# A scan's units taken two at a time: block-wise state, a carry over 128 rows, and the causal mask written by TensorE

**Profile.** One profiled execution on the slowest core, in us unless ns is written; L12 is line 12 of the kernel. 1 busy time (PEld: TensorE's weight loads), 2 busy tenths in 40 slices (PEclk: granted clock), 3 DMA queues, 4 the chain that ended last, 5 costly groups with the idle time before them and its releaser, 6 DMA issues. The chain is left out here.

```text
span 2603.0 us, 30448 instructions; the slowest of 8 cores (2576.6 to 2603.0 us)
## 1 busy us (share of the span) xinstructions
PE 1977.3 (76%) x10278; PEld 816.5 (31%) x10372; DVE 1703.8 (65%) x1400; ACT 1211.9 (47%) x1986; POOL 1492.8 (57%) x755
## 2 busy tenths in 40 slices
PE   6995878888799998856677667665488877767767
PEld 3553444444444443322122121111122222223325
DVE  3683333333321134446798899999999999899994
ACT  3662111111113455747676576665455455445442
POOL 2564333333320000227787788887889888889883
PEclk9996555555579999878888878777689889888888
DMA  3222111111010111256766656666755557775763
GB/s 91 75 59 74 35 35 31 31 31 31 22 34 13 30 37 37 60 128 161 170 168 160 147 159 166 152 160 166 161 147 152 143 131 176 170 166 147 171 158 90
DMA packets 149568, 278.19 MB, mean 107 GB/s; under 512 B 32060, under 2 KB 81320, under 8 KB 149416
## 3 DMA queue, kind: packets, MB, share of 16 engines
q1 hardware_dynamic: 149416, 276.25, 41.9%
HBM read 204.61 MB, written 70.98 MB: 106 GB/s over the span
## 5 line engine op out<-in xcount | busy, mean ns | idle before, releaser
L1897 POOL TENSOR_TENSOR SC<-SC,BRS 128x1024 f32<-128x1024 f32 x384 | 901.2, 2359 | 230.4 <-PE PY L694 113.8
L1748 DVE TENSOR_TENSOR_SCAN SC<-SC,CR,PU 128x1024 f32<-128x1024 f32 x245 | 575.0, 2347 | 75.7 <-ACT SC L1108 42.3
L694 PE MATMUL PU<-PTS,SELB 128*128 128x512 bf16 x594 | 217.8, 444 | 359.5 <-DVE SC L1748 329.0
L1108 ACT ACTIVATE SC<-SC,A 128x1024 f32<-128x1024 f32 x329 | 375.4, 1142 | 130.7 <-DMA SC<-dld 129.3
L1522 DVE TENSOR_TENSOR PU<-PU,BRS 128x1024 f32<-128x1024 f32 x329 | 397.9, 1209 | 39.7 <-PE PU L694 39.2
L1843 POOL TENSOR_TENSOR RB<-RB 128x768 f32<-128x768 f32 x64 | 139.0, 2171 | 337.7 <-ACT RB L1108 337.7
L694 PE MATMUL PY<-SC,CB 128*32 128x256 f32 x3072 | 281.0, 448 | 2.1 <-ACT YS L1108 1.4
L1522 DVE TENSOR_TENSOR PU<-PU,NEGB 128x768 f32<-128x768 f32 x64 | 62.1, 970 | 336.3 <-PE PU L694 336.3
L1108 ACT ACTIVATE RB<-PU 128x1024 f32<-128x1024 f32 (+1 forms) x76 | 74.8, 984 | 368.0 <-DVE PU L1522 363.2
L694 PEld LDWEIGHTS PU<-PTS,SELB 128*128 128x128 bf16 x658 | 52.9, 104 | 545.7 <-issue 538.9
L1748 DVE TENSOR_TENSOR_SCAN SC<-SC,PU 128x1024 f32<-128x1024 f32 x84 | 192.1, 2287 | 36.9 <-ACT SC L1108 26.7
(11 more groups left out here) (292 smaller groups left out, 3225.9 us busy)
## 6 DMA issues: line engine op xcount, KB each, us to landing
SC<-dld SPq DMA_DIRECT2D x192, 512.0 KB, 5.5
BRS<-bcd SPq DMA_DIRECT2D x64, 512.0 KB, 9.5
PTS<-ptd SPq DMA_DIRECT2D x288, 64.0 KB, 4.2
ptd<-RA SPq DMA_DIRECT2D x22, 576.0 KB, 4.4
yd<-YS SPq DMA_DIRECT2D x96, 128.0 KB, 3.8
tkd<-RB SPq DMA_DIRECT2D x32, 230.0 KB, 3.9
RA<-tkd SPq DMA_DIRECT2D x32, 230.0 KB, 2.5
RA<-tkd SPq DMA_DIRECT2D x64, 115.0 KB, 2.6
```

What stands on the lines that cost most here:

```text
L694: return nc.tensor.matmul(out, w, x, start=start, stop=stop, skip_group_check=True)
L1108: return ac.activation(out, in_, f, **kw)
L1748: v.tensor_tensor_scan(h, a, x, 0.0 if first else K.CR[:, gi:gi + 1], MUL, ADD).then_inc(S["s_scan"], 1)
L1897: po.tensor_tensor(K.HC[:, w % NHC, :], K.H[:, w % NH, :], K.BR[:, (w // 24) % NBR, 1, w % 2, :], MUL).then_inc(S["s_mulC"], 1)
```

**Timings so far.**

| | before |
|---|---|
| time, median of three | 2633.8 us (2622.66 to 2638.0) |
| the profiled execution's own time | 2604.74 us |
| its span, slowest core (core 0) | 2603.0 us; the cores 2576.6 to 2603.0 |
| busy, whole span | PE 76%, PEld 31%, DVE 65%, ACT 47%, POOL 57% |
| PE busy, tenths of 40 slices | 6995878888799998856997667665488877767767 |
| granted TensorE clock, tenths of 40 slices | 9996555555579999878888878777689889888888 |

**Reference program.**

```python
# B = 8 images, L = 4096 tokens, K = 2 directions, 6 heads each, P = 64, N = 32
dt = jax.nn.softplus(dt + dt_bias)
da = jnp.exp(dt * A)                       # A = -exp(A_logs), one per head
dtx = dt[..., None] * xh
def step(h, inp):                          # h: heads x 64 x 32
    da_t, dtx_t, B_t, C_t = inp
    h = da_t[..., None, None] * h + dtx_t[..., None] * B_t[:, :, None, :]
    y_t = jnp.einsum('bhpn,bhn->bhp', h, C_t)
    return (h, y_t)
_, ys = jax.lax.scan(step, h0, ...)
```

**Modification.** The 64 units are taken in rounds of two: TensorE does the state sums of the two old units, the carry decays, the masks with log decays and the scores of the two new ones, then the outputs of the two old ones. The causal mask is written by TensorE as a matmul of a bf16 identity with NEGB, and the log decays are added on top of it in PSUM; VectorE's add is gone. The state tile grows from 128 to 384 columns, one 32-row by 64-column block for each head and zeros elsewhere, so that the carry is a matmul over all 128 rows, without the semaphore b_carry between groups of rows. The carry decays come from 4 matmuls of 256 columns over 128 rows, in place of 8 of 128 columns over 32 rows. VectorE's two state updates are of 128x192 in place of 96 or 128 x 64. ScalarE does the Exp before the copy of the scores. The exponentials have 4 buffers in place of 3, the decay rows 2 in place of 3. Parts of the diff that only count semaphores or rename buffers are left out.

```diff
@@ -151,7 +151,19 @@
 
     def layer0(self):
         yield from self.step("b.setup")
-        yield from self.woven(64, "b.fetch", None, "b.prepare", "b.mix", "b.out", "b.add")
+        for u in range(2):
+            yield from self.step("b.fetch", u)
+        for r in range(33):
+            new, old = ((0, 1) if r < 32 else ()), ((-2, -1) if r else ())
+            for name, which, p in (("b.out", old, 0), ("b.prepare", new, 0), ("b.prepare", new, 1), ("b.prepare", new, 2),
+                                   ("b.out", old, 1)):
+                for q in which:
+                    self.steps.append((name, 2 * r + q, p))
+                    yield TURN
+            for q in range(2):
+                for name, u in (("b.mix", 2 * r + q), ("b.add", 2 * r + q - 2), ("b.fetch", 2 * r + q + 2)):
+                    if 0 <= u < 64:
+                        yield from self.step(name, u)
 
     def projection(self):
         yield from self.step("a.begin")
...
@@ -548,12 +564,14 @@
         self.AT = ra(128).rearrange("p (u i) -> p u i", u=64)
         self.DTT = ra(384).rearrange("p (u h) -> p u h", u=64)
         self.SB_, self.SL = (ra(768, 96).bitcast(BF).rearrange("p (a n) -> p a n", a=3) for _ in range(2))
-        self.HS = [[ra(128) for _ in range(2)] for _ in range(2)]
+        self.HS = [[ra(384) for _ in range(2)] for _ in range(2)]
         self.TK = [ra(460) for _ in range(NTK)]
         self.BW = [ra(192) for _ in range(3)]
-        self.RL = [rb(1536).bitcast(BF).rearrange("p (a n) -> p a n", a=2) for _ in range(3)]
-        self.EE = [rb(1024) for _ in range(3)]
+        self.RL = [rb(1536).bitcast(BF).rearrange("p (a n) -> p a n", a=2) for _ in range(2)]
+        self.EE = [rb(1024) for _ in range(4)]
         self.GS = [rb(128) for _ in range(2)]
+        self.ROWS1 = rb(16).bitcast(BF)
+        self.ONEB = rb(64).bitcast(BF)
         self.SUMS = rb(256)
         self.TRI, self.ONES = self.SUMS[:, 0:128], self.SUMS[:, 128:256]
 
...
@@ -767,13 +785,33 @@
                 t = pe.transpose(pb[0:96, j * 128:(j + 1) * 128], K.LN[:, j * 96:(j + 1) * 96], K.IDENT)
             t.then_inc(S["b_pe"], 1)
 
-    def b_prepare(u, hf):
+    def b_prepare(u, p):
 
         c, k = divmod(u, 2)
-        rl = K.RL[c % 3]
-        if hf == 0:
-
-            pb = bank(("b.prepare", u, 0), 0)
+        rl = K.RL[c % 2]
+        if p == 0:
+
+            if u == 0:
+                pe.wait_ge(*X.at("b_fill", 7))
+                pe.wait_ge(*X.at("b_zero", 1))
+            pe.wait_ge(*X.at(f"rows{c % 2}", 96 * (c // 2 + 1), "b"))
+            pb = bank(("b.prepare", u, 0))
+            for r in range(4):
+                q = (k * 6 + 2 * min(max(r - k, 0), 2)) * 128
+                mm(pb[32 * r:32 * r + 32, 256:512], K.ROWS1[:, :], rl[:, 0, q:q + 256], True, True)
+        if p == 1:
+
+            at0, at1 = bank(("b.prepare", u, 1)), X.bank(("b.prepare", u, 0))
+            mm(at0[:, :], K.ONEB, K.NEGB[:, :].unsqueeze(1).to_broadcast([128, 4, 128]), True, False)
+            mm(at1[:, 0:256], K.ONEB, K.NEGB[:, :].unsqueeze(1).to_broadcast([128, 2, 128]), True, False)
+            for h in range(6):
+                q = (k * 6 + h) * 128
+                out = at0[:, h * 128:h * 128 + 128] if h < 4 else at1[:, h * 128 - 512:h * 128 - 384]
+                t = mm(out, rl[:, 1, q:q + 128], rl[:, 0, q:q + 128], False, True)
+            t.then_inc(S["b_decay"], 1)
+        if p == 2:
+
+            pb = bank(("b.prepare", u, 2))
             rows = slice(96, 128) if k else slice(0, 32)
             if k:
                 for w in range(2):
...
@@ -781,38 +819,19 @@
             else:
                 t = mm(pb[:, 0:128], K.BC[rows, 1, c * 128:(c + 1) * 128], K.BC[rows, 0, c * 128:(c + 1) * 128], True, True)
             t.then_inc(S["pe_bank"], 1)
-            if u == 0:
-                pe.wait_ge(*X.at("b_fill", 9))
-            pe.wait_ge(*X.at(f"rows{c % 3}", 96 * (c // 3 + 1), "b"))
-            pb = bank(("b.prepare", u, 0), 1)
-            heads = range(4)
-        else:
-            pb = bank(("b.prepare", u, 1))
-            heads = range(4, 6)
-        for h in heads:
-            q, at = (k * 6 + h) * 128, h % 4 * 128
-            mm(pb[:, at:at + 128], rl[:, 1, q:q + 128], rl[:, 0, q:q + 128], True, True)
-        if hf:
-
-            for half, r in itertools.product(range(2), range(4)):
-                g = min(max(r - k, 0), 2)
-                q = (k * 6 + 2 * g + half) * 128
-                t = mm(pb[32 * r:32 * r + 32, 256 + 128 * half:384 + 128 * half], rl[0:32, 1, 0:32], rl[0:32, 0, q:q + 128],
-                       True, True)
-            t.then_inc(S["b_decay"], 1)
 
     def b_out(u, p):
         c, k = divmod(u, 2)
-        tk, ee = K.TK[u % NTK], K.EE[u % 3]
+        tk, ee = K.TK[u % NTK], K.EE[u % 4]
         x = [tk[:, h * 64:(h + 1) * 64] for h in range(6)]
         if p == 0:
 
-            pb = X.bank(("b.prepare", u, 0), 0)
+            pb = X.bank(("b.prepare", u, 2))
             pe.wait_ge(*X.at("act_copy", u + 1, "b"))
             pe.wait_ge(*X.at("b_dx", u + 1))
-            for half, r in itertools.product(range(2), range(3 + k)):
-                h = 2 * max(r - k, 0) + half
-                t = mm(pb[32 * r:32 * r + 32, 128 + 64 * half:192 + 64 * half], K.BW[u % 3][:, h * 32:(h + 1) * 32], x[h], True, True)
+            for half, g in itertools.product(range(2), range(3)):
+                h, r = 2 * g + half, g + k
+                t = mm(pb[32 * r:32 * r + 32, 128 + 64 * h:192 + 64 * h], K.BW[u % 3][:, h * 32:(h + 1) * 32], x[h], True, True)
             t.then_inc(S["b_st"], 1)
         else:
 
...
@@ -821,16 +840,13 @@
             if u > 1:
                 pe.wait_ge(*X.at("b_state", u - 1))
             else:
-                pe.wait_ge(*X.at("h0", 32))
+                pe.wait_ge(*X.at("h0", 96))
             pe.wait_ge(*X.at("b_mix", u + 1))
             for g in range(3):
-                r, at = 32 * (g + k), slice(g * 128, g * 128 + 128)
-                if g:
-                    pe.wait_ge(*X.at("b_carry", 2 * u + g))
+                at = slice(g * 128, g * 128 + 128)
                 for o in (0, 64):
-                    t = mm(py[o:o + 64, at], K.HS[k][c % 2][r:r + 32, o:o + 64], ee[r:r + 32, 768 + 2 * o:896 + 2 * o], True, False)
-                if g < 2:
-                    t.then_inc(S["b_carry"], 1)
+                    h = 2 * g + o // 64
+                    mm(py[o:o + 64, at], K.HS[k][c % 2][:, h * 64:h * 64 + 64], ee[:, 768 + 2 * o:896 + 2 * o], True, False)
                 for o in (0, 64):
                     h = 2 * g + o // 64
                     t = mm(py[o:o + 64, at], x[h], ee[:, h * 128:(h + 1) * 128], False, True)
...
@@ -1184,25 +1200,25 @@
             p2 = X.bank(("b.setup", 0, 4), 1)
             ac.wait_ge(*X.at("b_pe", 1))
             for k in range(2):
-                for r in range(3 + k):
-                    rows, g = slice(32 * r, 32 * r + 32), max(r - k, 0)
+                for r in range(4):
+                    rows, g = slice(32 * r, 32 * r + 32), min(max(r - k, 0), 2)
                     t = act(K.AT[rows, k::2, :], p2[rows, 0:384].rearrange("p (u h) -> p u h", u=64)[:, k::2, 2 * g:2 * g + 2], ACT.Exp)
             t.then_inc(S["b_act"], 1)
         if p == 6:
             ac.wait_ge(*X.at("b_dve", 5))
             act(K.S2, K.S2, ACT.Exp).then_inc(S["b_act"], 1)
 
-    def b_prepare(u, hf):
-        if hf == 0:
-            ac.wait_ge(*X.at("pe_bank", u + 1, "b"))
-            if u >= 2:
-                ac.wait_ge(*X.at("b_mix", u - 1))
-            act(K.GS[u % 2], X.bank(("b.prepare", u, 0), 0)[:, 0:128], ACT.Copy).then_inc(S["act_copy"], 1)
-        else:
-            ac.wait_ge(*X.at("b_causal", u + 1))
-            if u >= 3:
-                ac.wait_ge(*X.at("b_y", u - 2))
-            act(K.EE[u % 3], K.PU[:, u % 2, :], ACT.Exp).then_inc(S["b_exp"], 1)
+    def b_prepare(u, p):
+        if p < 2:
+            return
+        ac.wait_ge(*X.at("b_decay", u + 1))
+        if u >= 4:
+            ac.wait_ge(*X.at("b_y", u - 3))
+        act(K.EE[u % 4], K.PU[:, u % 2, :], ACT.Exp).then_inc(S["b_exp"], 1)
+        ac.wait_ge(*X.at("pe_bank", u + 1, "b"))
+        if u >= 2:
+            ac.wait_ge(*X.at("b_mix", u - 1))
+        act(K.GS[u % 2], X.bank(("b.prepare", u, 2))[:, 0:128], ACT.Copy).then_inc(S["act_copy"], 1)
 
     def c_begin(_, p):
         X.take_over(ac, "b")
...
@@ -1605,20 +1621,21 @@
             v.tensor_copy(K.SL[:, 1, :], s3).then_inc(S["b_dve"], 1)
             v.wait_ge(*X.at("b_dve", 14))
             tt(K.SL[:, 2, :], s3, K.SL[:, 1, :], SUB).then_inc(S["b_dve"], 1)
-
-    def b_prepare(u, hf):
-
-        if hf:
-            d = K.PU[:, u % 2, 0:768].rearrange("p (h t) -> p h t", h=6)
-            v.wait_ge(*X.at("b_decay", u + 1))
-            tt(d, d, K.NEGB[:, :].unsqueeze(1).to_broadcast([128, 6, 128]), ADD).then_inc(S["b_causal"], 1)
+        if p == 8:
+
```

(61 more changed lines are left out.)

**Estimate beforehand.** TensorE was taken to bound the 64-unit stage; without the stall it saves 100 us (about 2535 us), with 2.4 GHz about 250, rounded to 240 for low-clock stretches: 2395 us, range 2335 to 2550.

**Effect.** The kernel now needs 11.3% less time.

The changed kernel takes 2336.2 us (median of 4, 2325.53 to 2382.43) beside 2628.2 us before (median of 4, 2618.64 to 2638.0), a ratio of 0.8875 with a 95% interval of 0.882 to 0.893. The forecast was 2395 us with a range of 2335 to 2550. The ratio times 2628.2 us is 2332.5 us: the gain went past the near edge of the range by 2.5 us, less than the measurement resolves, but it was 296 us (0.1125 times 2628.2) where about 240 had been forecast.

A forecast was written before the change was run, and what follows sets the result against it.

The forecast's parts named there:

- the unit's time: Stage of 64 units: 7.86 us a unit falls to about 6.3 at unchanged clock, about 3.9 at 2.4 GHz.
- the wait: TensorE's stall in each unit for VectorE's state update, queued behind the mask's add: 1.54 us, should go.
- the output: A unit's output of 3.81 us gets shorter by an estimated 0.5 us, its carry having no handoffs.
- stretches at the low clock: Parts of the stage expected to stay slow; for them about 250 us saved was rounded to 240.
- The bound: In the 64-unit stage TensorE bounds: 81% busy at 1.2 GHz, the rest stall; GpSimd, about 2.7 us a unit, does not.
- The clock: Stage's granted clock rises from 0.50 (1.2 GHz) to 2.4 GHz, taking a unit from 6.3 to about 3.9 us.
- the larger term: The stage's clock rise to 2.4 GHz, bringing its saving from 100 us to about 250 us.
- its two reasons: Clock in the stage rises because nearly all matmuls cover 128 rows and because they follow without a gap.
- The mask: Moved to TensorE, its 768 further columns cost about 0.65 us a unit at 1.2 GHz, taking back the output's gain.

The follow-up runs named there:

- the old weave: Changed kernel with units one at a time, scores ahead of decays, instead of rounds: 2391.29 us; with the mask's add on VectorE too, 2531.6 us.

**Why the prediction fell short of the gain, though its direction held.**

**The main cause.** The stage of 64 units went from 7.86 to 3.39 us a unit (its length divided by 63), 281.5 us of the 292 us gained, for two reasons that help each other. The units are taken in rounds of two, so that TensorE no longer waits for VectorE's state update: with the rounds alone (their order and buffers, 32-row carry, mask on VectorE) the kernel took 2475 us against 2629 (ratio 0.943), 5.50 us a unit, at a clock still of 0.50 to 0.53. And the carry and its decays cover 128 rows in place of 32: added to the rounds that gave 2339 us (0.893), 3.55 us a unit, at a clock of 0.93 to 0.97 on the slowest core, 2.4 GHz nearly throughout. How the gain splits depends on the order: the 128 rows without the rounds (with a unit's scores ahead of its decays) gave only 0.969, 2532 us, at 0.55 to 0.74. The two alone make 5.7% and 3.1%, together 10.7%. The mask's move to TensorE brought the rest, 0.893 to 0.8875, which the ratios do not resolve; in the stage it is about 10 us, 223.4 to 213.7 us on the slowest core of each.

**The step that failed: the unit's time.** The forecast took a unit from 7.86 to 6.3 us at 1.2 GHz and from there to 3.9 us at 2.4 GHz, and by this it had 240 us come off; measured were 3.39 us a unit, or 3.37 by the distance between two rounds. The direction, the bound and the rise of the clock were right, and the miss is the size of two terms in the time at 1.2 GHz, the wait and the output (below). Even as written the terms, 7.86 less 1.54 and 0.5 and plus 0.65, make 6.47 and not 6.3. A round at 0.50 can be added up from the change's own rows (an estimate): 4.85 us from the carry decays to the first output, while the stage's first rounds still had 0.50, two outputs of 2.83 us, and 1.08 us for the state sums, together 11.6 us or 5.8 a unit.

```profile
243.20 0.62 PE L712 MATMUL PU<-RB 128*32 128x256 bf16 x8 [0.38 <-DMA RB<-RA]
...
248.05 2.83 PE L712 MATMUL PB<-RB,RA 128*64 128x128 f32 x24
```

From 5.8 to 3.37 us is a factor of 1.7, where the forecast had 1.6 from 6.3 to 3.9. So most of the 0.5 us a unit, 33 us in 64 units, was there before the clock rose. The 10 us taken off for stretches at the low clock were too many as well: the clock was 0.50 up to about 251 us only, 14 us into the stage. That is where the range's low edge of 2335 us was set too high; VectorE (67% busy) and GpSimd (70 to 75%) had room below 3.9 us.

**The bound, right.** The prediction said that TensorE bounds the stage, 81% busy at 0.50 with a wait of 1.54 us a unit. After the change the wait was 0.17 us in the round shown and TensorE 94 to 96% busy.

**The clock, right in its direction; of its two reasons one was shown to be enough for most of it.** The forecast put the larger term, a rise to 2.4 GHz, on 128-row matmuls that follow without a gap, and did not part the two. The runs did. TensorE 100% busy with 32-row carries, and the mask on VectorE, stayed at 0.50 to 0.53 on the slowest core (to 0.58 on others); with the mask's full-array matmuls beside the 32-row carries it had 0.62 to 0.85. With 128 rows in all but the scores, and rounds, it had 0.93 to 1.00 on the slowest cores (0.81 to 0.90 on two cores with the mask on VectorE), and 0.78 to 1.00 in the old weave with the mask on TensorE, even when only 82 to 84% busy. Ordering TensorE's carry matmuls by waits, or adding small 32-row matmuls between them, left it at 1.00. The gaps still count: 128-row matmuls in the old weave, mask on VectorE, with gaps of 1.58 to 2.23 us a unit, had 0.55 to 0.74. Why the rows count was not shown. The Trainium skill, "TensorE: Matmul & The Clock Gate", under "What's actually happening", has the half-rate state end once the engine has been busy; by that rule the rounds alone would have run at 2.4 GHz. There this case's trace does not agree: 65 of 65 us busy at 0.50, and the measurement decides.

**The wait's size, too small.** The prediction took the wait alone, 1.54 us, off a unit. Rounds alone took 2.36 us off by the stage's length (7.86 to 5.50), a little of it by short stretches above 0.50; where the clock was 0.50 two units took 11.42 us in place of 15.90, 2.24 us less a unit. Grouping like with like is part of the rest: the state sums of two units took 1.08 us where two single ones took 2 x 0.66, and the log and carry decays of two units 2.00 us where they took 2 x (0.61 + 0.72); together 0.45 us a unit. The remaining 0.25 us was not traced. The 15.90 us lie between the outputs of two odd units that follow one another, in the kernel before:

```profile
494.92 3.81 PE L694 MATMUL PY<-RB,RA 32*64 32x128 f32 x24
...
510.82 1.32 PE L694 MATMUL PY<-RB,RA 32*64 32x128 f32 x8
```

**The output's size, too small.** A unit's output was to get 0.5 us shorter at 1.2 GHz, by the missing handoffs. It went from 3.81 to 2.83 us at 0.50, and to 1.53 at 1.00. And the handoffs were not what it paid for: put back over 128 rows they left the kernel at 2332 us and the output at 1.67 us. Most of the price was in the switches between 32- and 128-row matmuls: with handoffs and such switches added to the changed kernel a unit took 4.09 us, with the handoffs alone 3.38, and the ratio went from 0.892 to 0.903. The Trainium skill, "TensorEngine Tiling (Array Packing)", under "Key Properties", has the engine drain when the tiling mode changes; the trace agrees, with 0.71 us a unit for three pairs of 16-column matmuls and the switches around them.

**The mask, right in its price and small where it stands.** It was forecast as about 0.65 us a unit on TensorE at 1.2 GHz. It measured that: in rounds with a 32-row carry the decays of two units took 3.21 us with the mask's matmuls and 1.93 without, both at 0.50, 0.64 us a unit. In the rounds with 128 rows the move of the add pays this back: with the add left on VectorE, VectorE was up to 93% busy and TensorE waited for it 0.93 and 0.17 us in one round; a unit took 3.55 us in place of 3.39, and 2339 us stands beside 2336 us. In the old weave the add mattered much more: with 128 rows and scores first the kernel took 2532 us with the add on VectorE and 2391 us without it, with TensorE's waits 1.58 and 2.23 us in place of 0.85. The state update waits behind the add there: in one unit of that kernel the add starts at 344.01 us and lasts 0.97, the add to Y follows at 344.88, and the state update starts only at 345.35.

**What to carry to other kernels.**

Where the granted clock stays at 0.50 with TensorE busy, look at how many rows the matmuls cover before looking for gaps; a 128-row matmul of 128 columns took no longer than a 32-row one (449 and 444 ns on average at 0.50, in the kernel before), and zero-padding the carry to 128 rows saved the switches and let the clock double. Close the gaps as well: the rounds alone gained 5.7% of the kernel, the 128 rows alone 3.1%, the two together 10.7%. Before a costly reordering is credited or blamed, put back one part at a time: the mask's move was worth 140 us in the old weave and some 10 us of the stage in the new one.

```profile
L694 PE MATMUL PY<-RB,RA 128*64 128x128 f32 x188 | 32.7, 449 | 0.0
L694 PE MATMUL PY<-RB,RA 32*64 32x128 f32 x188 | 32.5, 444 | 0.0
```

**What was not expected of the hardware.**

TensorE fully busy at half its clock for 300 us has been told above. Beside it, in the kernel after VectorE's product with C on the odd units takes 1561 ns where it took 583 before, for the same 128x256 elements.

```profile
L1538 DVE TENSOR_TENSOR RB<-RB,BRS 128x256 f32<-128x256 f32 x26 | 40.6, 1561 | 0.0
```

By their ends it and GpSimd's product of 128x768 take turns. In the kernel after GpSimd's starts first, and VectorE's ends 0.49 us behind it (341.91 and 341.42), nearly its whole usual 583 ns; so it does in 18 of the 19 rounds from 260 to 390 us, by 0.47 to 0.50 us (1.38 us in the other). In the kernel before the two start together, VectorE's takes its 0.59 us, and GpSimd's takes 2.30 us and ends 1.68 us behind it. So the later of the two appears to wait; no run changed their order alone. TensorE does not wait for it.

```profile
339.59 1.83 POOL L1860 TENSOR_TENSOR RB<-RB 128x768 f32<-128x768 f32 x1
340.40 1.51 DVE L1538 TENSOR_TENSOR RB<-RB,BRS 128x256 f32<-128x256 f32 x1
```

```profile
501.54 2.30 POOL L1843 TENSOR_TENSOR RB<-RB 128x768 f32<-128x768 f32 x1 [5.25 <-ACT RB L1108]
501.57 0.59 DVE L1522 TENSOR_TENSOR RB<-RB,BRS 128x256 f32<-128x256 f32 x1
```

Which of the two 32-row groups, the carry or its decays, weighs more on the clock was not parted; both were put back together.
